# Two attention layers: batch loops written out, first scores ahead of the values, group sums as guests in a score's slot

## The edit

- All batches are written out; there are no hardware loops in either layer.
- In the first layer the scores of step 0 come ahead of the first values, and the first score of step 1 ahead of value 3, on all engines.
- A group sum no longer has a place in the ring. It is written into the slot of the next score, which waits for VectorE to have read it.
- ScalarE makes the norm's high part in two halves of 512 columns, one before and one after the step's last transposed parts.
- The last query projection of the next batch comes after all four output tiles, and its transfers come after the stores.

```diff
@@ -117,10 +117,8 @@
 
 def over_batches(eng, body):
 
-    body(0, False)
-    with eng.Fori(1, B - 1, 1) as b:
-        body(b, False)
-    body(B - 1, True)
+    for b in range(B):
+        body(b, b == B - 1)
 
 
 def split_weights(nc, x, w_in, v_in, t_in, scratch, pairs_dram, vecs, tables, b2, turned, norm, n_hi, n_lo):
@@ -474,6 +472,7 @@
         proj_full, proj_hi, proj_read = sem("proj_full"), sem("proj_hi"), sem("proj_read")
         v_full, v_hi_done, v_read = sem("v_full"), sem("v_hi_done"), sem("v_read")
         slot_full = sem("slot_full")
+        group_full, group_read = sem("group_full"), sem("group_read")
         act_released = sem("act_released")
         dve_released = sem("dve_released")
         max_ready = sem("max_ready")
@@ -520,11 +519,9 @@
             for s in range(STEPS):
                 items.append(("S", s, 0))
                 items.append(("S", s, 1))
-                if s in (MEANS_AT, VARS_AT):
-                    items.append(("GN", s))
             return items + [("OUT", m) for m in range(KT)]
 
-        ring = Slots([], order(False), ("S",), ("GN", "OUT"))
+        ring = Slots([], order(False), ("S",), ("OUT",))
         ring_last = Slots([], order(True), ring.act_kinds, ring.dve_kinds, ring)
 
         def cols_of(n):
@@ -654,7 +651,7 @@
                 for m in range(KT):
                     residual(m)
                 if not last:
-                    for n in (Q + 1, Q + 2, LATE):
+                    for n in (Q + 1, Q + 2):
                         item(PAIRS, n)
                 for m in range(KT):
                     if not last:
@@ -663,6 +660,8 @@
                     if m >= 1:
                         store(m - 1)
                 store(KT - 1)
+                if not last:
+                    item(PAIRS, LATE)
 
             over_batches(sp, body)
             for m in range(KT):
@@ -718,6 +717,8 @@
                     g, t = s // JT, s % JT
                     qs = slice(t * P, (t + 1) * P)
                     r.wait_free(pe, act_released, dve_released, b, ("S", s, e))
+                    if e == 0 and s - 1 in (MEANS_AT, VARS_AT):
+                        pe.wait_ge(group_read, b * 2 + (1 if s - 1 == MEANS_AT else 2))
                     if t == 0 and e == 0:
                         for k in KS:
                             pe.wait_ge(*copied(b, g, k))
@@ -780,17 +781,18 @@
                         mm.then_inc(slot_full, 1)
 
                 def group_stats(s, product):
-                    r.wait_free(pe, act_released, dve_released, b, ("GN", s))
-                    product(pe, b + 1, slot[:, r.slot(("GN", s)), 0:KT]).then_inc(slot_full, 1)
-
+                    host = ("S", s + 1, 0)
+                    r.wait_free(pe, act_released, dve_released, b, host)
+                    product(pe, b + 1, slot[:, r.slot(host), 0:KT]).then_inc(group_full, 1)
+
+                scores(0, 0)
+                scores(0, 1)
                 project_v(0)
                 project_v(1)
-                scores(0, 0)
-                scores(0, 1)
                 project_v(2)
+                scores(1, 0)
                 project_v(3)
                 project_v(4)
-                scores(1, 0)
                 scores(1, 1)
                 project_v(5)
                 project_v(6)
@@ -829,10 +831,10 @@
                     project(b, STEPS + LAG + 1, PAIRS, Q + 2)
                 for m in range(2):
                     project_out(m, [PAIRS - 1])
+                for m in range(2, KT):
+                    project_out(m, range(PAIRS))
                 if not last:
                     project(b, STEPS + LAG + 2, PAIRS, LATE)
-                for m in range(2, KT):
-                    project_out(m, range(PAIRS))
 
             over_batches(pe, body)
 
@@ -889,18 +891,28 @@
                     nc.scalar.activation(o_mid[own, u % 2], mix[own, c % 2, 0:QU], ACT.Copy
                                          ).then_inc(mix_read, 1)
 
+                def next_hi(ct, half):
+                    cols = slice(half * HALF, (half + 1) * HALF)
+                    if half == 0:
+                        act.wait_ge(x_loaded[ct], x_count(b, True))
+                        act.wait_ge(norm.chain, b * norm.CHAIN + (norm.CHAIN + 6))
+                    done = nc.scalar.activation(n_hi[:, ct, cols], x_tile(ct, True)[:, cols], ACT.Identity,
+                                                bias=norm.b[:, ct:ct + 1], scale=norm.a[:, ct:ct + 1])
+                    if half == 1:
+                        done.then_inc(norm.hi_done, 1)
+
                 def unit_his(u):
                     act.wait_ge(mix_added, b * MIXED + (u + 1))
                     nc.scalar.activation(o_hi[:, u // QUARTERS, cols_of(u)], o_mid[:, u % 2], ACT.Copy).then_inc(unit_hi, 1)
 
+                exponentials(0, 0)
+                exponentials(0, 1)
                 v_hi(0)
                 v_hi(1)
-                exponentials(0, 0)
-                exponentials(0, 1)
                 v_hi(2)
+                exponentials(1, 0)
                 v_hi(3)
                 v_hi(4)
-                exponentials(1, 0)
                 exponentials(1, 1)
                 v_hi(5)
                 v_hi(6)
@@ -915,6 +927,8 @@
                         exponentials(s, 0)
                     for g, n in items_at(s, last):
                         item_hi(b, s, g, n)
+                    if NORM_AT <= s < NORM_AT + KT:
+                        next_hi(s - NORM_AT, 0)
                     turn_his(c, 2)
                     if c >= 1:
                         sides(c - 1)
@@ -923,8 +937,7 @@
                         unit_his((c - 3) // 2)
                     if NORM_AT <= s < NORM_AT + KT:
                         ct = s - NORM_AT
-                        act.wait_ge(x_loaded[ct], x_count(b, True))
-                        norm.tile_hi(act, b + 1, ct, x_tile(ct, True), n_hi[:, ct])
+                        next_hi(ct, 1)
                 sides(STEPS - 1)
                 if not last:
                     item_hi(b, STEPS + LAG, PAIRS, Q + 1)
@@ -990,18 +1003,18 @@
                             dve.wait_ge(x_loaded[ct], x_count(b, False))
                             norm.half_stats(ct, k, x_tile(ct, False))
 
-                v_lo(0)
-                v_lo(1)
                 maxima(0, 0)
                 maxima(0, 1)
                 inverses(0, 0)
+                inverses(0, 1)
+                v_lo(0)
+                v_lo(1)
                 v_lo(2)
-                inverses(0, 1)
+                maxima(1, 0)
                 v_lo(3)
+                inverses(1, 0)
                 v_lo(4)
-                maxima(1, 0)
                 maxima(1, 1)
-                inverses(1, 0)
                 v_lo(5)
                 inverses(1, 1)
                 v_lo(6)
@@ -1023,12 +1036,11 @@
                         maxima(s, 1)
                     turn_los(c, 3)
                     if s == MEANS_AT:
-                        dve.wait_ge(slot_full, r.full(b, ("GN", s)))
-                        norm.after_means(dve, b + 1, slot[:, r.slot(("GN", s)), 0:KT], dve_released,
-                                         r.dve_done(b, ("GN", s)))
+                        dve.wait_ge(group_full, b * 2 + 1)
+                        norm.after_means(dve, b + 1, slot[:, r.slot(("S", s + 1, 0)), 0:KT], group_read, b * 2 + 1)
                     if s == VARS_AT:
-                        dve.wait_ge(slot_full, r.full(b, ("GN", s)))
-                        norm.after_vars(int(last), slot[:, r.slot(("GN", s)), 0:KT], dve_released)
+                        dve.wait_ge(group_full, b * 2 + 2)
+                        norm.after_vars(int(last), slot[:, r.slot(("S", s + 1, 0)), 0:KT], group_read)
                     next_stats(s)
                     if s == COEF_AT:
                         norm.coefficients(dve, b + 1, int(last))
@@ -1037,12 +1049,10 @@
                 if not last:
                     item_lo(b, STEPS + LAG, PAIRS, Q + 1)
                     item_lo(b, STEPS + LAG + 1, PAIRS, Q + 2)
-                residual(0)
-                residual(1)
+                for m in range(KT):
+                    residual(m)
                 if not last:
                     item_lo(b, STEPS + LAG + 2, PAIRS, LATE)
-                residual(2)
-                residual(3)
 
             over_batches(dve, body)
 
@@ -1081,7 +1091,7 @@
                     if c >= 3 and c % 2 == 1:
                         unit_los((c - 3) // 2)
                     if s == VARS_AT:
-                        norm.power(pool, dve_released, r.dve_done(b, ("GN", s)))
+                        norm.power(pool, group_read, b * 2 + 2)
                     if NORM_AT <= s < NORM_AT + KT:
                         ct = s - NORM_AT
                         norm.tile_lo(pool, b + 1, ct, x_tile(ct, True), n_hi[:, ct], n_lo[:, ct])
@@ -1093,11 +1103,8 @@
 
 def over_pairs(eng, body):
 
-    body(0, 0, False)
-    with eng.Fori(0, (B - 2) // 2, 1) as i:
```

(5 more changed lines are left out.)

## The program it belongs to

```python
# layer 0: 8 heads of 64 channels
n = group_norm(x, 32 groups, gn_w, gn_b, eps=1e-5)
q, k, v = split(einsum('dc,bchw->bdhw', qkv_w, n).reshape(B, 8, 3 * 64, H, W), 3, axis=2)
attn = softmax(einsum('bnchw,bncyx->bnhwyx', q, k) / sqrt(512))   # over all 1024 keys
o = einsum('bnhwyx,bncyx->bnchw', attn, v)
x = einsum('dc,bchw->bdhw', out_w, o) + out_b + x
# layer 1: one head of 512 channels
h = group_norm(x, 32 groups, gn_scale, gn_bias, eps=1e-6)
q, k, v = wq @ h + bq, wk @ h + bk, wv @ h + bv
attn = softmax(einsum('bci,bcj->bij', q, k) * 512 ** -0.5)
x = x + wp @ einsum('bcj,bij->bci', v, attn) + bp
```

## Where the time went without the edit

| | before |
|---|---|
| time, median of 3 runs | 3608.2 us (3605.74 to 3617.35) |
| the profiled execution's own time | 3614.2 us |
| its span in the profile | 3612.4 us |
| granted TensorE clock, mean | 0.978 |
| TensorE busy | 3432.7 us (95%), 22656 matmuls |
| VectorE busy | 2128.5 us (59%) |
| ScalarE busy | 1841.8 us (51%) |
| GpSimd busy | 1008.2 us (28%) |

### Profiler output for the unedited kernel

The page is one execution under the profiler, slowest core; times in us unless marked ns, Lnnn a source line. Parts: engine busy times, 40 slices in busy tenths (PEclk is TensorE's granted clock), DMA queues, the critical chain, the costliest instruction groups (busy, mean ns, idle before and its releaser), DMA issues. The chain is left out here.

```text
span 3612.4 us, 65764 instructions
## 1 busy us (share of the span) xinstructions
PE 3432.7 (95%) x22656; PEld 3086.4 (85%) x22656; DVE 2128.5 (59%) x3559; ACT 1841.8 (51%) x3511; POOL 1008.2 (28%) x916
## 2 busy tenths in 40 slices
PE   6999999999999999999999999889999999999999
PEld 4898898898898798799889889779888888888988
DVE  2686587487488488478668758744443444434432
ACT  2687487388388478477658748812122222221211
POOL 1244244145145234234424414501010110101100
PEclk8999999999999999999999999999999999999999
DMA  6433432432433433423333243221121211112101
GB/s 273 120 97 90 129 92 74 145 97 75 152 86 88 130 90 100 140 76 96 97 121 100 79 138 89 66 93 47 59 71 36 71 47 59 58 48 70 47 24 36
DMA packets 197804, 325.74 MB, mean 90 GB/s; under 512 B 22976, under 2 KB 154176, under 8 KB 195648
## 3 DMA queue, kind: packets, MB, share of 16 engines
q1 hardware_dynamic: 197440, 321.11, 29.9%
HBM read 176.31 MB, written 44.04 MB: 61 GB/s over the span
## 5 line engine op out<-in xcount | busy, mean ns | idle before, releaser
L1057 POOL TENSOR_SCALAR probs<-probs,inverse 128x1024 f32<-128x1024 f32 x512 | 575.4, 1124 | 1190.6 <-DVE inverse L971 1189.2
L975 DVE TENSOR_TENSOR pt_lo<-turn,pt_hi 128x512 fp32r<-128x512 f32 x1024 | 700.5, 685 | 57.6 <-ACT pt_hi L878 37.0
L878 ACT ACTIVATE pt_hi<-turn 128x512 fp32r<-128x512 f32 x1024 | 611.3, 597 | 160.4 <-PE turn L746 135.7
L870 ACT ACTIVATE probs<-slot,neg_max 128x1024 f32<-128x1024 f32 x512 | 569.6, 1113 | 186.3 <-DVE neg_max L965 186.3
L746 PE MATMUL turn<-tables,probs 128*128 128x128 f32 x4096 | 620.2, 274 | 33.8 <-DVE pt_lo L975 21.9
L965 DVE TENSOR_REDUCE neg_max<-slot 128x1 f32<-128x1024 f32 x512 | 622.1, 1218 | 13.9 <-PE slot L730 12.1
L746 PEld LDWEIGHTS turn<-tables,probs 128*128 128x128 f32 x4096 | 485.3, 141 | 122.6 <-DVE pt_lo L975 51.0
L730 PE MATMUL slot<-k_both,q_both 128*128 128x512 f32 x2048 | 556.8, 395 | 22.6 <-ACT probs L870 20.9
L762 PE MATMUL mix<-pt_hi,vt 128*128 128x256 f32 x2048 | 494.4, 323 | 3.2 <-DVE pt_lo L975 2.4
L730 PEld LDWEIGHTS slot<-k_both,q_both 128*128 128x128 f32 x2048 | 352.3, 189 | 73.4 <-ACT probs L870 24.1
L762 PE MATMUL mix<-pt_lo,vt 128*128 128x256 f32 x2048 | 410.6, 282 | 0.0
(11 more groups left out here) (143 smaller groups left out, 6338.3 us busy)
## 6 DMA issues: line engine op xcount, KB each, us to landing
q_both<-stage SPq DMA_DIRECT2D x496, 128.0 KB, 2.4
x_in<-x SPq DMA_DIRECT2D x120, 512.0 KB, 3.9
w_qk<-w_split_dram SPq DMA_DIRECT2D x64, 512.0 KB, 3.9
w_vo<-w_split_dram SPq DMA_DIRECT2D x64, 512.0 KB, 6.6
k_both<-stage SPq DMA_DIRECT2D x496, 64.0 KB, 2.0
probs<-x SPq DMA_DIRECT2D x32, 512.0 KB, 5.1
x<-probs SPq DMA_DIRECT2D x32, 512.0 KB, 8.9
y<-x SPq DMA_DIRECT2D x32, 512.0 KB, 5.0
```

What stands on the lines that cost most here:

```text
L870: nc.scalar.activation(probs[:, k, :], slot[:, r.slot(("S", i, e)), :], ACT.Exp, bias=neg_max[:, k:k + 1], accum_out=total[:, k:k + 1]).th ...
L878: nc.scalar.activation(pt_hi[:, a], turn[:, a % 2], ACT.Copy).then_inc(turn_hi, 1)
L975: nc.vector.tensor_tensor(pt_lo[:, a], turn[:, a % 2], f(pt_hi[:, a]), ALU.subtract).then_inc(turn_lo, 1)
L1057: nc.gpsimd.tensor_scalar(probs[:, k, :], probs[:, k, :], inverse[:, k:k + 1], 1.0, ALU.mult, ALU.mult).then_inc(probs_ready, 1)
```

## Expected

The prediction took TensorE to bound the kernel, busy 3432.7 of 3612.4 us. Savings of 18, 29, 3 and 3 us sum to 53 us, taken as 46 after some waits return: 3562 us, range 3545 to 3585.

## Measured

Faster: a run takes 1.7% less time than it did.

| | before | after |
|---|---|---|
| time, median | 3607.7 us (3605.7 to 3617.4) | 3547.8 us (3544.7 to 3550.9) |
| ratio after / before | | 0.9825, 95% interval 0.981 to 0.984 |
| the profiled execution's own time | 3614.2 us | 3546.3 us |
| its span | 3612.4 us | 3544.4 us |
| granted TensorE clock, mean | 0.978 | 0.985 |

The account below looks back on a forecast made before the run.

Parts of the forecast that it names:

- the change can only give back TensorE's idle time: First layer: TensorE is busy 3432.7 of 3612.4 us, so only its small, countable waits can be saved.
- Cover for the value weights: First-layer batch boundaries: 3.2 us of matmuls and 1.4 us more load lead save 29 of 33 us over seven.
- Group sums as guests: First-layer norm: sums in the next score's slot cut sixteen 1.31 us waits, 20.9 us in all, saving 18 us.
- Copies in halves: Waits under n_lo (8.0 us) and some of those behind pt_lo (21.9 us) shorten: 3 us saved.
- Written-out loops: Second layer: written-out loops may end issue waits of 3.6 and 1.6 us: 3 us saved.
- Given back: Waits of 0.2 to 0.6 us for the output residual, and for score slots, return: 53 us saved becomes 46.
- The code-supply risk: Twelve formerly looped batch bodies, two 3.7 us issue gaps each, add 89 us: about 3651 us; chance of slower 0.03.

## Looking back

### Why the prediction had the direction and the main waits right, and the gain too small

**Main cause.** The new order at the boundary between two batches of the first layer brought most of the 60 us. Two scores and a projection now run while the next batch's value weights are still being loaded, and the loads no longer stand behind that projection's transfers. With the old order alone put back, loops written out and all else changed, the kernel took 3591.9 us instead of 3547.8: 44 us. Each of seven batches then took 7.4 us more: 4.1 us of waiting, and 3.4 us more in which TensorE did the same matmuls, because of stretches at a lower clock.

**The step that failed: the clock was not in the sum.** The prediction held that the change can only give back TensorE's idle time: it counted the wait at a boundary between batches, 4.7 us, and took TensorE's busy time as fixed. In the kernel before, the granted clock was 0.74 to 0.83 over the 20 us around each boundary, in stretches of 7 to 10 us at 1.2 GHz instead of 2.4; after the change it was 1.00 at all seven. TensorE's busy time in seven batches fell from 1919.1 to 1891.6 us: 27.5 us that no row of waits shows. With the old order put back, 23.6 us of them returned (1915.2 us). The forecast gain was 46 us and the measured one 60, so this term is larger than what was missing; the copies in halves and the first batch took a part of it away again. The Trainium skill, "TensorE: Matmul & The Clock Gate", section "HAM oscillation — how this bites in real kernels", prices throttled time at 1 - 1.2/2.4, that is half of its length. The trace agrees: the 58 us at the lower clock at the seven boundaries of the kernel before (from the mean clocks: 6.8 us four times, 10.4 us three times) would be 29 us by that price, and 27.5 us were measured.

**Cover for the value weights: right that the wait goes, with a help that was not counted.** 3.2 us of matmuls and 1.4 us of lead were to save 29 of 33 us; all 33 went. Not in the sum was that the loads would land sooner with the projection's transfers behind them in the queue instead of ahead: in 4.8 us instead of 6.6, the median of all. With the projection and its transfers alone put back, loads took 6.4 us again and the kernel 3578.6 us: idle time of 2.1 to 4.3 us a boundary returned, and a lower clock at three of the seven. So the scores alone are too little cover.

**Group sums as guests: right.** As a guest in the next score's slot, a sum was to save 18 us. The sixteen waits of 1.31 us went entirely, 20.9 us, since VectorE's 0.15 us copy ends as TensorE arrives. With the sums back in slots of their own the kernel took 3567.6 us, 20 us more; in the trace seven batches took 15.9 us more, for fourteen of the sixteen waits.

**Copies in halves: wrong in sign.** 3 us of gain were forecast, but the halves cost 5 us: with one whole copy the kernel took 3542.6 us. The ratios of the two kernels to the one before, 0.981 and 0.9825, have intervals that overlap, but in the traces every batch took 276.0 us with whole copies and 276.9 to 277.2 with halves. Two halves of 0.80 us take ScalarE longer than one whole of 1.23 us, and the first half stands ahead of a copy that TensorE waits for through VectorE. TensorE's wait behind the low part of the transposed probabilities grew from 21.9 to 38.8 us in all; with whole copies it was 23.5 us. What the halves gave, 2.0 us of waits for the norm's low part and 8.1 us behind GpSimd's scaling (7.6 and 10.0 us with whole copies, 5.6 and 1.9 us with halves), was less.

**Written-out loops: right that the end of the loops shares in the gain, wrong on where.** 3 us were forecast in the second layer. Its two waits under issue, 3.6 us together, did go, but six periods between two of its batches took 914.2 us before and 914.5 after: TensorE was busy 3.8 us longer in them (893.7 against 889.9), at a mean clock of 0.97 instead of 0.98. So the clock took the gain back; the same six periods took 908 to 915 us in the six experiments, none of which changes the order of work there. In the first layer the loops' gain depends on the order. Written out in the kernel before, with the old order, they gave 6 us (3602.1, ratio 0.9986, interval 0.9976 to 0.9996). In the new order, putting them back cost 17 us (3565.2); 12 us show in the seven batches of the trace, 6.7 of them as gaps of 1.2 to 1.5 us under issue ahead of the first scores. Under the old order most of such a gap fell inside the wait for the weights: at the seven boundaries TensorE waited 33.0 us with the loops and 27.8 without. The parts don't add up to the whole: 44 + 17 + 20 - 5 = 76 us taken one by one, 60 us together. The overlap of loops and order makes 11 of these 16 us (17 less 6); the other 5 are not explained.

**Given back: about the forecast size by luck, in another place.** 7 us were set aside for residual and slot waits; those came to 0.6 us. Instead the first batch, up to its variance sum, lost 6.3 us: its first score, now ahead of the values, waits 7.0 us instead of 1.8 for copies of queries that are still in flight, and a stretch at half clock follows (0.77 over the 14 us around it, 1.00 before the change).

**The code-supply risk did not come.** The strongest way to slower was written-out code that stalls the supply of instructions, at 3651 us. The written-out code executed fewer instructions (58962 against 65764), and moved 3.77 MB of them instead of 4.63 MB by the two instruction queues; TensorE's waits under issue in the first layer went from 11.7 us to none.

**Left open.** Of the 68 us between the two profiled executions, 6.2 lie in the last 204 to 210 us of the kernel, where one ran at a clock of 1.00 and the other at 0.97 with the same order of work; five of the six experiments had 210 us there, the sixth 207. So the medians, 60 us apart, are the better figure. What sets whether a given gap lowers the clock was not settled: at the last two boundaries of the kernel before with written-out loops, waits of 4.0 us brought a stretch of 3.4 us and none. Nor was it settled how much of the cover at a boundary is the late projection's own 1.4 us and how much its transfers' new place behind the weight loads.

### What to carry to other kernels

Look at the granted clock in short windows around every recurring gap of TensorE, and count what it loses there beside the wait: here 4.1 us of waiting at a boundary brought 3.4 us more. Fill a wait for weights with matmuls whose operands are long there, check that they are there in the first round too, and look what stands ahead of the loads in the transfer queue. Before a copy is split so that it fits between others, see which of the others someone waits for: the split costs its fixed part twice (here 2 x 0.80 - 1.23, about 0.4 us more), and the first half may land ahead of the critical one.

### What the hardware showed that was not expected

- Idle time of 3.4 to 6.6 us on TensorE once in 287 us came with 7 to 10 us at half clock at every boundary of the kernel before (mean clock 0.74 to 0.83 over 20 us), and with 2.1 to 3.0 us, in the changed kernel with the last projection put back, there was none.
- ScalarE's scaled copy took 0.80 us for 128x512 and 1.23 us for 128x1024: half the columns, 65% of the time.
- The end of a hardware loop showed as a gap of 1.2 to 1.5 us under issue on TensorE where nothing else was waited for, and added little where TensorE waited for a transfer anyway: 33.0 us of waits at seven boundaries with the loops, 27.8 without.
- The value weights' loads of 512 KB landed in 4.5 to 6.0 us at the first boundary when they were issued over 10 us, and in 5.2 to 8.3 us when three of them left together behind a projection's transfers.
